# Value gathers shared between ScalarE and GpSimd, normalisation moved to GpSimd, transposed values copied by ScalarE

**Profiler page.** How to read it: one execution, slowest core, us unless ns; L and a number is a source line. 1 busy time by engine, 2 the same in 40 slices (tenths; PEclk the granted TensorE clock), 3 DMA queues, 4 the chain that set the end, 5 groups by cost and what they waited for, 6 DMA issues and landing times. The chain is left out here.

```text
span 3734.8 us, 140635 instructions
## 1 busy us (share of the span) xinstructions
PE 2884.0 (77%) x47950; PEld 1848.5 (49%) x47950; DVE 2251.5 (60%) x3740; ACT 2167.8 (58%) x4972; POOL 1164.1 (31%) x3712
## 2 busy tenths in 40 slices
PE   4506888888888888888888888888885479999955
PEld 1203555545455554555455455545553147777845
DVE  3236677678767777777776786677663343333322
ACT  1104777877777777778677777777885133333300
POOL 1012445345434534544453454444441000000000
PEclk9999998998998999899899989989897677877777
DMA  2332544554454455445445544544322866777779
GB/s 74 115 90 72 150 124 106 142 149 100 119 152 121 106 147 143 102 122 152 116 109 143 141 105 119 150 118 106 78 40 51 172 220 146 153 144 149 151 211 291
DMA packets 829339, 485.43 MB, mean 130 GB/s; under 512 B 571591, under 2 KB 808520, under 8 KB 823528
## 3 DMA queue, kind: packets, MB, share of 16 engines
q1 hardware_dynamic: 766032, 410.50, 44.5%
q10 hardware_dynamic: 62720, 67.46, 6.9%
HBM read 264.57 MB, written 209.19 MB: 127 GB/s over the span
## 5 line engine op out<-in xcount | busy, mean ns | idle before, releaser
L539 POOL COPY Ksel<-Kexp 96x128 int32 x3136 | 916.6, 333 | 1107.6 <-PE ps L1159 1023.7
L896 DVE TENSOR_REDUCE Mx<-ps 128x2 f32<-128x512 f32 x1568 | 1036.1, 681 | 253.7 <-PE ps L1141 248.7
L745 ACT ACTIVATE Pr<-ps 128x1024 f32<-128x1024 f32 x784 | 800.6, 1021 | 492.9 <-PE ps L1159 458.8
L665 ACT ACTIVATE Vsel<-Vpx 64x72 f32 x3136 | 815.5, 260 | 95.5 <-DMA Vpx<-v_dram 26.4
L1141 PE MATMUL ps<-Ksel,Qbd 96*128 96x256 bf16 x3136 | 638.8, 287 | 82.4 <-DVE Mx L896 70.9
L1177 PE MATMUL ps<-Pr,Vsel 128*9 128x64 f32 x25088 | 526.8, 227 | 68.3 <-ACT O L673 35.0
L1159 PEld LDWEIGHTS ps<-Qbd,Ksel 99*128 99x128 bf16 x6272 | 435.1, 101 | 168.8 <-issue 152.3
L1177 PEld LDWEIGHTS ps<-Pr,Vsel 128*9 128x9 f32 x25088 | 383.2, 93 | 257.7 <-issue 256.4
L1159 PE MATMUL ps<-Qbd,Ksel 99*128 99x128 bf16 x6272 | 506.7, 226 | 3.8 <-DMA Qbd<-MT 3.2
L1141 PEld LDWEIGHTS ps<-Ksel,Qbd 96*128 96x128 bf16 x3136 | 209.0, 99 | 380.0 <-issue 303.0
L885 DVE SCALAR_TENSOR_TENSOR XT<-VH,taps,XT 128x448 f32<-128x448 f32 x448 | 317.0, 707 | 30.5 <-DVE XT L885 1.0
(11 more groups left out here) (164 smaller groups left out, 3294.3 us busy)
## 6 DMA issues: line engine op xcount, KB each, us to landing
q_dram<-Pq SPq DMA_DIRECT2D x336, 112.0 KB, 2.1
k_dram<-Pk SPq DMA_DIRECT2D x336, 112.0 KB
Kexp<-k_dram ACTq DMA_DIRECT2D x112, 336.0 KB, 4.1
Qbd<-q_dram SPq DMA_DIRECT2D x224, 168.0 KB, 3.3
Vpx<-v_dram ACTq DMA_DIRECT2D x224, 126.0 KB, 3.5
s_dram<-S SPq DMA_DIRECT2D x8, 2048.0 KB, 13.5
Sin<-s_dram SPq DMA_DIRECT2D x64, 256.0 KB, 5.2
z_dram<-Zs SPq DMA_DIRECT2D x128, 128.0 KB, 2.4
```

Of the source, the lines that this page charges most:

```text
L539: nc.gpsimd.tensor_copy(dst[:, w, :, k, :], src[:, :, bass.ds(win[k] * (PX // 2), PX // 2)])\
L665: nc.scalar.activation(Vsel[par][half, w, k // 2], Vpx[b][half, bass.ds(win[k], 1)], ACT.Copy).then_inc(v_gathered, 1)
L745: nc.scalar.activation(Pr[k][:].rearrange("q c p h x -> q (c p h x)"), ps[:, ST0 + 2 * k:ST0 + 2 * k + 2, :].rearrange("q a b -> q (a b)") ...
L896: nc.vector.tensor_reduce(Mx[u % 2][:, 2 * half:2 * half + 2, w], ps[:, half, :].rearrange("q (p k) -> q p k", p=2), AX.X, ALU.max).then_i ...
```

**Old kernel.**

| | before |
|---|---|
| median of 3 runs | 3736.75 us (3732.72 to 3745.78) |
| the profiled execution | 3736.57 us, span 3734.8 us |
| TensorE busy | 2884.0 us (77%) |
| VectorE busy | 2251.5 us (60%) |
| ScalarE busy | 2167.8 us (58%) |
| GpSimd busy | 1164.1 us (31%) |
| granted TensorE clock, mean | 0.892 of full speed |

**Task.**

```python
xw = windows of layernorm(x)                       # (N, 49, 64 pixels, 64)
qkv = xw @ qkv_w + qkv_b
r_idx = top_k(mean_q @ mean_k^T, 4)                # 4 windows for each window
k_sel, v_sel = kv gathered by r_idx
attn = softmax(einsum(q * SCALE, k_sel))           # 8 heads of 8
out = einsum(attn, v_sel)
out = (out + depthwise_conv3x3(v)) @ wo_w + wo_b
x = x + out
t = tokens(x);  t = t + spectral_mixer(layernorm(t))
```

**Patch.** GpSimd gathers two of a window's four value blocks (slots 0 and 2), ScalarE the other two. The multiplication by Rb moves from VectorE (window 5 of the next unit) to GpSimd (window 4, ahead of the square of the second layer norm). The copy of the transposed values from PSUM moves from VectorE to ScalarE and no longer adds a bias; the values' bias is multiplied by the output weights once, at the start, and added to the output bias.

```diff
+V_ACT = [1, 3]
+V_POOL = [0, 2]
@@ SyncE
-                for n in range(4):
-                    sp.dma_start(bvt[:, m, HEADS * n:HEADS * n + HEADS, :].rearrange("q h e -> q (h e)"),
-                                 qkv_b[2 * C:3 * C].partition_broadcast(PX)).then_inc(w_loaded, 16)
@@ GpSimd
+            def gather_v(g, u, w):
+                b, par = u // NWIN, u % 2
+                hold(pool, "pool", pv_done, (g - 2) * NWIN + w + 1)
+                win = {k: pool.snap(vregs[k], min_val=0, max_val=WINDOWS - 1) for k in V_POOL}
+                for k in V_POOL:
+                    half = slice(PX * (k % 2), PX * (k % 2) + PX)
+                    nc.gpsimd.tensor_copy(Vsel[par][half, w, k // 2], Vpx[b][half, bass.ds(win[k], 1)])\
+                        .then_inc(v_pooled, 1)
+            def normalise(g, u):
+                hold(pool, "pool", rb_loaded, g * 64 + 64)
+                flat = O[u % 2][:].rearrange("c w a q -> c (w a q)")
+                nc.gpsimd.tensor_tensor(flat, flat, Rb[:, :], ALU.mult).then_inc(on_ready, 1)
...
             def slot(d, u, first, last):
                 for w in range(NWIN):
                     if w == TURN - 1 and not (last and u == UNITS - 1):
                         split_max(g + 1)
+                    if not (last and u == UNITS - 1):
+                        fetch_v((u + 1) % UNITS, w)
+                        gather_v(g + 1, (u + 1) % UNITS, w)
                     if not (last and u >= UNITS - 2):
                         gather_k((u + 2) % UNITS, w)
                     if w == 3 and u <= LAST and not last:
                         square(e * NWIN + u, e * NWIN - 9 + min(u, 2))
+                    if w == 4 and not (first and u == 0):
+                        normalise(g - 1, (u - 1) % 2)
                     if w == 4 and load is not None:
                         square2(load[0] * NWIN + load[1], e * NWIN + (0 if last else min(u, LAST) + 1))
@@ ScalarE
+            def keep_vt(t, sub):
+                w0, nw = 4 * sub, 4 - sub
+                hold(act, "act", vt_ready, t * 2 + sub + 1)
+                nc.scalar.activation(Vt[:, :, w0 * HEADS:(w0 + nw) * HEADS, 0:HD],
+                                     ps[0:PX, MISC, 0:nw * 128].rearrange("q (m w e) -> q m w e", m=2, e=HD),
+                                     ACT.Copy).then_inc(vt_sb, 1)
...
-                for k in range(TOPK):
+                for k in V_ACT:
                     half = slice(PX * (k % 2), PX * (k % 2) + PX)
                     nc.scalar.activation(Vsel[par][half, w, k // 2], Vpx[b][half, bass.ds(win[k], 1)],
                                          ACT.Copy).then_inc(v_gathered, 1)
...
+                    if w == 2 and behind:
+                        keep_vt(lag, 0)
+                    if w == 4 and behind:
+                        keep_vt(lag, 1)
@@ VectorE
+            nc.vector.tensor_tensor(wob[:, :], wob[:, :], ps[:, MISC, 2:3], ALU.add).then_inc(bias_sb, 1)
...
-                    if w == 2 and behind:
-                        keep_vt(lag, 0)
-                    if w == 4 and behind:
-                        keep_vt(lag, 1)
...
-                    if w == 5 and prev:
-                        normalise(g - 1, (u - 1) % 2)
@@ TensorE
+            last_mm = mm(ps[:, MISC, 2:3], wo[:, :], bv[:, :], start=True, stop=True)
...
-                hold(pe, "pe", v_gathered, (g * NWIN + w + 1) * TOPK)
+                hold(pe, "pe", v_gathered, (g * NWIN + w + 1) * len(V_ACT))
+                hold(pe, "pe", v_pooled, (g * NWIN + w + 1) * len(V_POOL))
```

More of the change, by code:

```diff
@@ L105, in attention @@
         bv = sb("bv", [128, 1])
-        bvt = sb("bvt", [PX, 2, 4 * HEADS, HD])
         taps = sb("taps", [128, 9])
@@ L175, in attention @@
         bias_sb = sem("bias_sb")
+        rb_filled = sem("rb_filled")
         x_loaded = sem("x_loaded")
@@ L222, in attention @@
         v_gathered = sem("v_gathered")
+        v_pooled = sem("v_pooled")
         s_ready = sem("s_ready")
@@ L252, in attention @@
         LAST = NWIN - 1
-        N_W = 3 + 2 * 8
+        N_W = 3 + 2 * 4
         WIN_F = HEADS * (HD + 1)
@@ L460, in slot @@
                 if u == 2:
-                    hold(sp, "sp", v_gathered, d * (UNITS * NWIN * TOPK))
+                    hold(sp, "sp", v_gathered, d * (UNITS * NWIN * len(V_ACT)))
+                    hold(sp, "sp", v_pooled, d * (UNITS * NWIN * len(V_POOL)))
                     store_idx(1)
@@ L518, in _ @@
             regs = [pool.alloc_register(f"pool_win{k}") for k in range(TOPK)]
+            vregs = [pool.alloc_register(f"pool_vwin{k}") for k in range(TOPK)]
             def square(t, after):
@@ L540, in gather_k, with fetch_v @@
                         .then_inc(k_gathered, 1)
+            def fetch_v(u, w):
+                pool.load(vregs, idxrow[0:1, u // NWIN, bass.ds((u % NWIN * NWIN + w) * TOPK, TOPK)])
+            def gather_v(g, u, w):
[10 more added lines that the diff above has]
+                nc.gpsimd.tensor_tensor(flat, flat, Rb[:, :], ALU.mult).then_inc(on_ready, 1)
             def split_max(g):
@@ L555, in _ @@
                 square(i, 0)
+            pool.wait_ge(rb_filled, 1)
             pool.wait_ge(k_loaded[0], 16 * NWIN)
@@ L562, in _ @@
             split_max(0)
+            pool.wait_ge(v_loaded[0], 32 * NWIN)
+            for w in range(NWIN):
+                fetch_v(0, w)
+                gather_v(0, 0, w)
             def slot(d, u, first, last):
@@ L570, in slot @@
                         split_max(g + 1)
+                    if not (last and u == UNITS - 1):
+                        if w == 0 and u + 1 == NWIN:
+                            hold(pool, "pool", v_loaded[1], d * (32 * NWIN) + 32 * NWIN)
+                        if w == 0 and u + 1 == UNITS:
+                            hold(pool, "pool", v_loaded[0], e * (32 * NWIN) + 32 * NWIN)
+                        fetch_v((u + 1) % UNITS, w)
+                        gather_v(g + 1, (u + 1) % UNITS, w)
                     if not (last and u >= UNITS - 2):
@@ L591, in _ @@
             square2(tiles - 2, tiles)
+            normalise(duos * UNITS - 1, 1)
             square2(tiles - 1, tiles)
@@ L599, in _ @@
             act.wait_ge(cleared, 4)
-            act.wait_ge(qk_cleared, 2)
+            act.wait_ge(qk_cleared, 3)
             for m in range(2):
@@ L653, in keep_v @@
                                      ACT.Identity, bias=bv[:, 0:1]).then_inc(vs_ready, 1)
+            def keep_vt(t, sub):
+                w0, nw = 4 * sub, 4 - sub
+                hold(act, "act", vt_ready, t * 2 + sub + 1)
+                if sub == 0:
+                    hold(act, "act", vt_stored, t * 16)
+                nc.scalar.activation(Vt[:, :, w0 * HEADS:(w0 + nw) * HEADS, 0:HD],
+                                     ps[0:PX, MISC, 0:nw * 128].rearrange("q (m w e) -> q m w e", m=2, e=HD),
+                                     ACT.Copy).then_inc(vt_sb, 1)
             def fetch_v(u, w):
@@ L661, in gather_v @@
                 hold(act, "act", pv_done, (g - 2) * NWIN + w + 1)
-                win = [act.snap(r, min_val=0, max_val=WINDOWS - 1) for r in regs]
-                for k in range(TOPK):
+                win = {k: act.snap(regs[k], min_val=0, max_val=WINDOWS - 1) for k in V_ACT}
+                for k in V_ACT:
                     half = slice(PX * (k % 2), PX * (k % 2) + PX)
@@ L687, in load_v @@
                         .then_inc(v_loaded[b], 16)
-            act.wait_ge(bias_sb, 2)
+            act.wait_ge(bias_sb, 3)
             log_var(0)
@@ L697, in _ @@
                 keep_v(i)
+                keep_vt(i, 0)
+                keep_vt(i, 1)
                 if i < LAST:
@@ L771, in slot @@
                         if u == 6:
-                            hold(act, "act", v_gathered, (d * UNITS + NWIN) * (NWIN * TOPK))
+                            hold(act, "act", v_gathered, (d * UNITS + NWIN) * (NWIN * len(V_ACT)))
+                            hold(act, "act", v_pooled, (d * UNITS + NWIN) * (NWIN * len(V_POOL)))
                         load_v(e, 0, u - 6)
                     if w == 6 and u == 13 and not last:
-                        hold(act, "act", v_gathered, (d * UNITS + UNITS) * (NWIN * TOPK))
+                        hold(act, "act", v_gathered, (d * UNITS + UNITS) * (NWIN * len(V_ACT)))
+                        hold(act, "act", v_pooled, (d * UNITS + UNITS) * (NWIN * len(V_POOL)))
                         load_v(e, 1, 0)
@@ L794, in _ @@
             nc.vector.memset(wk[:], 0.0).then_inc(qk_cleared, 1)
-            nc.vector.memset(Vt[:], 1.0)
+            nc.vector.memset(Vt[:], 1.0).then_inc(qk_cleared, 1)
             for m in range(2):
                 nc.vector.memset(Ksel[m][QROWS:SROWS, :, :, :, :], -1.0).then_inc(signs_ready, 1)
-            nc.vector.memset(Rb[:, :], 1.0)
+            nc.vector.memset(Rb[:, :], 1.0).then_inc(rb_filled, 1)
             nc.vector.memset(ps[:, OB, :], 1.0).then_inc(bank_set, 1)
@@ L802, in _ @@
```

(8 more changed lines are left out.)

**Predicted.** TensorE, running in order, was taken to set the pace, with the wait for the second layer norm's variance decisive. Terms +238, +45, -34, -70 and 0 sum to +179, taken as about +145 after win-back: 3880 us, range 3770 to 3990.

**Outcome.** New time over old: 1.0744, so slower.

The kernel after takes 4014.99 us (median of 4 runs, 3992.43 to 4023.71), the kernel before 3734.73 us beside it: a ratio of 1.0744, 95% interval 1.0694 to 1.0794. It is slower, as forecast, but by 280 us where 145 were forecast, and above the range.

A forecast was written before the change was run, and what follows sets the result against it.

The forecast's parts named there:

- The square starts 2.8 to 5.9 us later: Second layer norm's square on GpSimd, behind the normalisation, waits for Rb; TensorE's variance matmul waits 54 times 4.4 us: +238 us.
- The normalisation is longer on GpSimd: In the 58 units without a square, normalising on GpSimd instead of VectorE takes 0.77 us longer: +45 us.
- the projection's wait for it goes away in the units with a square: TensorE's projection no longer waits for the normalisation in units with a square; 68 us over 112 units: -34 us.
- Relief of ScalarE and VectorE: Less work on these engines helps only through TensorE's waits for them, 142 us over 112 units, half counted: -70 us.
- The value gathers and the transposed copies fit into idle time of GpSimd and ScalarE: Attention stage: the gathers moved to GpSimd and the copies moved to ScalarE cost nothing: 0 us.
- Some of the stall is won back: Other engines catch up while TensorE stalls at the variance matmul, lowering the sum from +179 to about +145 us.
- strongest way to a faster kernel: Rb lands at once (+151) and all listed waits vanish (-68 - 142): about 3680 us; faster was given 0.2.

**Why the direction was right and the size wrong.**

The main cause of the measured loss is the place of the normalisation in GpSimd's program, ahead of the square of the second layer norm. GpSimd works in order, so the square waits for the round trip of Rb, the inverse softmax sums, through DRAM and for a normalisation of 2.08 us, and TensorE, in order too, waits for the square: 241.7 us in all against 32.0 before. With nothing changed but the order of these two calls, the kernel took 3837.5 us instead of 4015.0, 1.025 times the time before instead of 1.074 (each ratio is to the kernel before as timed beside that run, 3735 to 3751 us). With the square ahead of the gathers as well it took 3781.4 us (1.010).

Point by point, the terms of the prediction against the two profiled executions, whose spans differ by 255.8 us (3990.6 to 3734.8; the profiled execution after is the fastest of its four, and by the medians the difference is 280 us):

- The square starts 2.8 to 5.9 us later, 54 times 4.4: +238 us. The mechanism was right, and the size nearly: TensorE's wait for the square grew by 209.7 us, to 56 times 4.3.
- The normalisation is longer on GpSimd (+45), and the projection's wait for it goes away in the units with a square (-34): +11 in sum. The projection's wait grew by 39.6 us. The normalisation took 2.08 us and not the estimated 1.86 (twice the square's 927 ns). With the square ahead of the gathers and the normalisation, and so no long stall in front of the projection, normalising on GpSimd (1.010) instead of VectorE (0.987) cost 87 us.
- Relief of ScalarE and VectorE reaches TensorE only through three waits for them, half of 142: -70. These three shrank by 29 us in all (for the maxima 70.9 to 65.5, for the values of the next duo 40.4 to 30.8, for its keys 42.5 to 28.4). The largest relief came in a wait that was not listed, for ScalarE's copy of the output: 35.0 to 1.1. All waits other than those for the square and the normalisation together leave 255.8 - 209.7 - 39.6 - 52.9 (the last point) = -46 us. "Only" was wrong as well, for the two other moves also shortened the stall: with the normalisation alone moved, TensorE waited 283.6 us for the square, with the whole change 241.7.
- The value gathers and the transposed copies fit into idle time of GpSimd and ScalarE: 0. For the gathers this was wrong, since idle time on average says nothing of what stands in front of an urgent call. With the normalisation on VectorE, but the gathers in front of the square, the kernel was 1.2% slower than before; with the gathers of windows 3 and 4 behind it, 0.8% faster: their place cost 1.9%, 72 us. In the whole change this cost is mostly hidden, since GpSimd, after the gathers, still waits for Rb in 100 of 112 units. The cost of the transposed copies was not measured by itself.
- Some of the stall is won back, because the other engines catch up in it: -34. This is the step that failed most. Nothing is seen to be won back beyond the waits counted above, and instead TensorE came out of the stalls at a lower clock: its busy time rose by 52.9 us for the same matmuls (2884.0 to 2936.9), with the mean granted clock of the attention stage falling from 0.93 to 0.88. In that stage TensorE was busy 443 us at the lower of the clock's two levels, 0.50 of full speed, and 323 us in the kernel before; all 48 waits for the square that were longer than 3 us, of which the kernel before has none, ended at that level. With the square ahead of the gathers and the normalisation, TensorE's busy time was back at 2880.4 us. With 34 us not won back and 53 us added, this term accounts for 87 of the 111 us by which the forecast of +145 missed the 256 of the profiled executions; the other terms, each wrong by up to 29 us, come to 24 of it.

The prediction's strongest way to a faster kernel, Rb landing as soon as it is issued and all the listed waits gone, was not near: GpSimd waited for Rb in 100 of 112 units, and the three waits lost 29 us.

What the change could have brought is small but there: with the normalisation left on VectorE and the value gathers behind the square, the kernel took 3722.9 us, 0.992 of the time before (0.990 to 0.994). How these 0.8%, 29 us, divide between the gathers and the transposed copies was not tried.

**What to carry to other kernels.**

Before work is moved to an engine with idle time, read what stands behind the new place in that engine's program: an operation that waits for a transfer delays everything behind it, and a busy share of 31% does not show that. Put the call that the limiting engine waits for first, those that can wait for a transfer last. And price a stall of TensorE above its length, because the matmuls behind it can run at half clock: here 249 us of added waits for the square and the normalisation came with 53 us of added busy time. Count no win-back unless a row shows it.

**What the hardware showed beside this.**

VectorE's scaling of the first layer norm, which reads two tiles of SBUF, took 616 ns in the median before and 1536 after, though nothing in it had changed. The timeline of the kernel after, 1800 to 1900 us, shows one beside the normalisation:

```profile
1819.71 2.07 POOL L560 TENSOR_TENSOR O<-O,Rb 128x896 f32<-128x896 f32 x1 [2.01 <-DMA Rb<-rsums_dram]
...
1819.96 2.30 DVE L867 TENSOR_TENSOR Xn<-Cen,Rs 128x448 f32<-128x448 f32 x1
...
1821.93 2.59 PE L1147 MATMUL ps<-O,woh 128*64 128x448 f32 x4 [2.39 <-POOL O L560]
```

It starts 0.25 us after the normalisation and ends 0.48 us after it, and every scaling longer than 1 us ends so, within 5 ns; with the normalisation on VectorE its median was 616 ns again. By the Trainium skill (SBUF — State Buffer, Who interferes with whom), a VectorE instruction with two SBUF inputs contends with a GpSimd instruction that reads SBUF, and the order of issue decides which of the two is blocked; the trace agrees (1536 against 616 ns, VectorE's being the later). TensorE did not wait longer for it: the query matmul's wait for this scaling was 18.1 us before and 17.2 after. What it cost by delaying VectorE's later work was not measured.

For an add of two inputs of 2048 fp32 elements the Trainium skill (GPSIMD Engine Reference, 3.1 Elementwise — side-by-side cycle accounting) gives GpSimd 1.96 times VectorE's time; the trace comes near it for this product of 896, with 2082 against 1094 ns, 1.90 times. For the copy of a value block, with one input, GpSimd took 254 ns in the mean and ScalarE 251 in the kernel after and 260 before.
